# One measurement for two chained norms, row statistics inside the attention, and readers that wait per tile

### Which function is being tuned?

```python
def _layernorm(x, axis=-1, eps=1e-05):
    m = jnp.mean(x, axis=axis, keepdims=True)
    v = jnp.var(x, axis=axis, keepdims=True)
    return (x - m) / jnp.sqrt(v + eps)
...
# _L1_ffn_ref, the decoder layer; its x is a layer norm's result
    def rmsnorm(x, w):
        return x * jax.lax.rsqrt(jnp.mean(x * x, axis=-1, keepdims=True) + EPS) * w
...
    h = x + attention(rmsnorm(x, ln1_w), wq, wk, wv, wo)
    return h + moe(rmsnorm(h, ln2_w), gate_w, w1, w2, w3)
...
    x = x + 0.5 * _L0_ffn_ref(_layernorm(x, axis=-1), ...)    # routed SwiGLU mixture, stage s1
    x = x + _L0_attn_ref(_layernorm(x, axis=-1), ...)         # windowed attention, a0
    x = x + 0.5 * _L0_ffn_ref(_layernorm(x, axis=-1), ...)    # s2
    x = x + 0.5 * _L1_ffn_ref(_layernorm(x, axis=-1), ...)    # decoder layer: attention d1a, mixture d1m
    x = x + _L1_attn_ref(_layernorm(x, axis=-1), ...)         # gated recurrence, rg
    x = x + 0.5 * _L1_ffn_ref(_layernorm(x, axis=-1), ...)    # d2a, d2m
```

### What does the change do?

A decoder layer's two norms become one. The rows are measured once, and the second factor is taken from the first's variance: std2 is the first factor squared times the variance, to which epsilon is added before the second Sqrt; the squared mean of the normalised rows is left out of it. VectorE writes hres tile by tile, and ScalarE scales each tile as it arrives. In the stage behind an attention the row statistics are taken inside the attention's last group, one tile behind each tile's output. Readers on TensorE wait per pair of tiles. The decoder's value projection uses PSUM banks 4 to 7 instead of 2 and 3.

```diff
+        self.std2, self.rstd2 = self.stats[:, :, 0], self.stats[:, :, 1]
...
+    def part(self, tiles):
+
+        return self.done, self.turns * NT // 2 + -(-tiles // 2)
+
+    def row_stats(self, t):
+        i = self.core.nc.vector.bn_stats(self.core.stats[:, t, :], self.src[:, t, :])
+        if t == NT - 1:
+            i.then_inc(self.stats_done, 1)
 
     def vector(self, dve):
         c, v = self.core, self.core.nc.vector
-        dve.wait_ge(*self.src_ready)
-        for t in range(NT):
-            i = v.bn_stats(c.stats[:, t, :], self.src[:, t, :])
-        i.then_inc(self.stats_done, 1)
-        dve.wait_ge(self.stats_done, self.nth + 1)
+        if not self.measured_early:
+            dve.wait_ge(*self.src_ready)
+            for t in range(NT):
+                self.row_stats(t)
+        dve.wait_ge(self.stats_done, self.measured + 1)
         for t in range(NT):
             i = v.bn_aggr(c.mv[:, t, :], c.stats[:, t, :])
         i.then_inc(self.aggr_done, 1)
-        dve.wait_ge(self.aggr_done, self.nth + 1)
-        if self.gain is None:
+        dve.wait_ge(self.aggr_done, self.measured + 1)
+        if self.gain is None or self.first is not None:
             v.tensor_scalar(c.var[:, :], c.mv[:, :, 1], LN_EPS, None, ALU.add).then_inc(self.var_ready, 1)
         else:
             v.tensor_tensor(c.std[:, :], c.mv[:, :, 0], c.mv[:, :, 0], ALU.mult).then_inc(self.square_done, 1)
...
         dve.wait_ge(self.std_ready, self.nth + 1)
         v.reciprocal(c.rstd[:, :], c.std[:, :]).then_inc(self.rstd_ready, 1)
         dve.wait_ge(self.rstd_ready, self.nth + 1)
-        for t in range(NT if self.gain is None else 0):
-            v.tensor_scalar(self.rows[:, t, :], self.src[:, t, :], c.mv[:, t, 0:1], c.rstd[:, t:t + 1],
-                            ALU.subtract, ALU.mult).then_inc(self.xn_ready, 1)
-        for j in range(NT // 2 if self.turned else 0):
+        if self.first is not None:
+            v.tensor_tensor(c.std2[:, :], c.rstd[:, :], c.rstd[:, :], ALU.mult).then_inc(self.square_done, 1)
+            dve.wait_ge(self.square_done, self.squares + 1)
+            v.tensor_tensor(c.std2[:, :], c.std2[:, :], c.mv[:, :, 1], ALU.mult).then_inc(self.square2_done, 1)
+            dve.wait_ge(self.square2_done, self.pairs + 1)
+            v.tensor_scalar(c.var[:, :], c.std2[:, :], LN_EPS, None, ALU.add).then_inc(self.var_ready, 1)
+        for t in range(NT if self.gain is None or self.first is not None else 0):
+            to = self.rows if self.first is None else self.first
+            v.tensor_scalar(to[:, t, :], self.src[:, t, :], c.mv[:, t, 0:1], c.rstd[:, t:t + 1],
+                            ALU.subtract, ALU.mult).then_inc(self.xn_ready if self.first is None else self.kept_ready, 1)
+            if self.first is not None and t == 0:
+                dve.wait_ge(self.std_ready, self.nth + 2)
+                v.reciprocal(c.rstd2[:, :], c.std2[:, :]).then_inc(self.rstd_ready, 1)
+        for j in range(NT // 2):
             dve.wait_ge(self.hi_ready, self.turns * NT // 2 + j + 1)
...
         s.activation(c.std[:, :], c.var[:, :], ACT.Sqrt).then_inc(self.std_ready, 1)
-        if self.gain is not None:
+        src, rstd = self.src, c.rstd
+        if self.first is not None:
+            src, rstd = self.first, c.rstd2
+            act.wait_ge(self.var_ready, self.nth + 2)
+            s.activation(c.std2[:, :], c.var[:, :], ACT.Sqrt).then_inc(self.std_ready, 1)
+            act.wait_ge(self.rstd_ready, self.nth + 2)
+        elif self.gain is not None:
             act.wait_ge(self.rstd_ready, self.nth + 1)
-            for t in range(NT):
-                s.activation(self.rows[:, t, :], self.src[:, t, :], ACT.Copy,
-                             scale=c.rstd[:, t:t + 1]).then_inc(self.xn_ready, 1)
-        for j in range(NT // 2 if self.turned else 0):
+        for t in range(NT if self.gain is not None else 0):
+            if self.first is not None:
+                act.wait_ge(self.kept_ready, self.pairs * NT + t + 1)
+            s.activation(self.rows[:, t, :], src[:, t, :], ACT.Copy,
+                         scale=rstd[:, t:t + 1]).then_inc(self.xn_ready, 1)
+        for j in range(NT // 2):
...
     def tensor(self, pe):
         c = self.core
-        for t in range(NT if self.turned else 0):
-            pe.wait_ge(self.xn_ready, self.nth * NT + t + 1)
+        for t in range(NT):
+            pe.wait_ge(self.xn_ready, self.turns * NT + t + 1)
             for k in range(KC):
                 at = k * 2 * P + (t % 2) * P
...
     def logits(self, pe):
         c, nc = self.core, self.core.nc
-        pe.wait_ge(*self.norm.ready)
         pe.wait_ge(self.weight_split, 2)
         for t in range(NT):
+            pe.wait_ge(*self.norm.part(t + 1))
...
+    V_BANK, V_BANKS = 4, 4
...
-        pe.wait_ge(*self.norm.ready)
 
         def project(item):
             g, parity, t = item
+            if self.rope and self.opening(g) and t < 3:
+                pe.wait_ge(*self.norm.part((2, 4, NT)[t]))
+            if not self.rope and self.opening(g) and t < 2:
+                pe.wait_ge(self.v_rows_ready, self.stage * NT + NT - 1 + t)
             if t == 0:
                 pe.wait_ge(self.wqkv_split, self.PARTS * (g + 1))
...
         def project_v(t):
             if t == 0:
                 pe.wait_ge(self.wv_split, self.stage + 1)
-            ge(pe, self.v_rows_ready, self.stage * NT + t - 1)
+            pe.wait_ge(*self.norm.part(t + 1))
+            if t >= self.V_BANKS:
+                pe.wait_ge(self.v_rows_ready, self.stage * NT + t - self.V_BANKS + 1)
             for k in range(KC):
-                i = product(nc, c.psum[:, self.T_BANK + t % 2, :], c.xnT[:, k, t * P:(t + 1) * P], self.w_v[:, k, :],
+                i = product(nc, c.psum[:, self.V_BANK + t % self.V_BANKS, :], c.xnT[:, k, t * P:(t + 1) * P], self.w_v[:, k, :],
...
             act.wait_ge(self.v_proj, self.stage * NT + t + 1)
-            a.activation(self.v_rows[t * 2 // NT][:, t % (NT // 2), :, :], c.psum[:, self.T_BANK + t % 2, :].rearrange("p (g n) -> p g n", n=self.d),
+            a.activation(self.v_rows[t * 2 // NT][:, t % (NT // 2), :, :], c.psum[:, self.V_BANK + t % self.V_BANKS, :].rearrange("p (g n) -> p g n", n=self.d),
...
                     dve.wait_ge(self.o_ready, m_g * NT + m + 1)
                     v.tensor_tensor(self.dst[:, m, :], c.psum[:, self.O_BANK, 0:C], self.dst[:, m, :],
                                     ALU.add).then_inc(self.o_used, 1)
+                    if self.next_norm and left == 0 and m_g is g:
+                        dve.wait_ge(self.o_used, m_g * NT + m + 1)
+                        self.next_norm.row_stats(m)
...
         halves = [(q, half) for q in range(NR) for half in range(2)]
         for n, (q, half) in enumerate(halves):
+            if n < 2:
+                pe.wait_ge(*self.norm.part((n + 1) * NT // 2))
...
-        def add(name, src, gain, make):
-            norm = Norm(core, name + "_norm", src, stages[-1].ready, gain)
-            prev = [stage for stage in stages if not isinstance(stage, Norm)][-1]
+        def add(name, src, gain, make, first=None):
+            prev = stages[-1]
+            norm = Norm(core, name + "_norm", src, prev.ready, gain, first)
+            if isinstance(prev, Attention):
+                prev.next_norm, norm.measured_early = norm, True
...
         def decoder(name):
-            stages.append(Norm(core, name + "_rows", core.x, stages[-1].ready, rows=core.hres))
-            add(name + "a", core.hres, core.gain1, lambda n, norm, prev: Attention(
-                core, n, att1, norm, prev, core.hres, G1, D1, core.causal, False))
+            add(name + "a", core.x, core.gain1, lambda n, norm, prev: Attention(
+                core, n, att1, norm, prev, core.hres, G1, D1, core.causal, False), first=core.hres)
```

More of the change, by code:

```diff
@@ L107, in __init__ @@
         self.raw = self.keep("raw", [P, 2, 2048])
-        self.norms = self.rms_norms = self.turned_norms = 0
+        self.std2, self.rstd2 = self.stats[:, :, 0], self.stats[:, :, 1]
+        self.norms = self.rms_norms = self.turned_norms = self.norm_pairs = self.measured = 0
         self.families = {}
@@ L112, in __init__ @@
         self.norm_sems = [self.sem("norm_" + n) for n in
-                          "stats aggr square var std rstd xn xnT hi done".split()]
+                          "stats aggr square var std rstd xn xnT hi done kept square2".split()]
     def keep(self, name, shape, dt=F32):
@@ L152, with __init__ @@
 class Norm:
[L156 to L162, removed]
+    def __init__(self, core, name, src, src_ready, gain=None, first=None):
+        self.core, self.src, self.src_ready, self.gain, self.first = core, src, src_ready, gain, first
+        self.rows, self.measured_early = core.xn, False
+        self.measured, self.nth, self.squares, self.turns = core.measured, core.norms, core.rms_norms, core.turned_norms
+        self.pairs = core.norm_pairs
```

(17 more changed lines are left out.)

### Where does the old version spend its time?

One profiled execution on the slowest core, in us unless ns is written; L12 is line 12 of the kernel. 1 busy time (PEld: TensorE's weight loads), 2 busy tenths in 40 slices (PEclk: granted clock), 3 DMA queues, 4 the chain that ended last, 5 costly groups with the idle time before them and its releaser, 6 DMA issues.

```text
span 2151.1 us, 33789 instructions
## 1 busy us (share of the span) xinstructions
PE 1786.2 (83%) x10700; PEld 1520.8 (71%) x10700; DVE 1200.9 (56%) x2633; ACT 961.3 (45%) x2799; POOL 1101.9 (51%) x820
## 2 busy tenths in 40 slices
PE   2995899977948999996399994975999999549996
PEld 2895788967846777775288883754777777448886
DVE  5546787766465777776233326035677777523333
ACT  1342445532426777775033324052776776313332
POOL 7625554458045555644678722113555544486932
PEclk9998999988979999998599996986999999769998
DMA  7241000013320000010344422000000001134522
GB/s 226 94 140 54 1 26 11 21 46 105 116 57 13 25 13 12 17 39 28 102 160 152 155 62 59 0 1 8 25 13 12 24 5 40 59 124 133 184 69 74
DMA packets 111636, 134.98 MB, mean 63 GB/s; under 512 B 20112, under 2 KB 97424, under 8 KB 111248
## 3 DMA queue, kind: packets, MB, share of 16 engines
q1 hardware_dynamic: 86128, 98.35, 14.5%
q10 hardware_dynamic: 19232, 18.09, 2.5%
q0 software_dynamic: 6144, 16.79, 2.5%
HBM read 105.67 MB, written 27.53 MB: 62 GB/s over the span
## 4 chain that ended last, share of the span: by engine, by line
PE 56%; DVE 19%; ACT 13%; issue 6%; POOL 3%; DMA 1%; ACTq 1%; DVEq 0%; SPq 0%; POOLq 0%
PE psum L76 17%; PE psum L78 15%; PE psum L77 15%; ACT d2a_pr L1283 3%; ACT d1a_pr L1283 3%; PE psum L1523 2%; DVE d1a_pT_lo L1371 2%; DVE d2a_pT_lo L1371 2%; POOL scattered L436 2%; DVE x L462 1%; DVE stats L174 1%; PE psum L1159 1%; DVE d2a_kT_lo L1327 1%; DVE d1a_kT_lo L1327 1%; ACT d2a_kT_hi L1255 1%
## 5 line engine op out<-in xcount | busy, mean ns | idle before, releaser
L1039 POOL TENSOR_TENSOR d2a_pr<-d2a_pr,d2a_col 128x512 f32<-128x512 f32 x64 | 93.9, 1468 | 156.0 <-DVE d2a_col L1396 156.0
L1039 POOL TENSOR_TENSOR d1a_pr<-d1a_pr,d1a_col 128x512 f32<-128x512 f32 x64 | 93.9, 1467 | 154.4 <-DVE d1a_col L1396 154.4
L233 PE MATMUL psum<-ident,xn 128*128 128x128 f32 x128 | 31.4, 426 | 124.4 <-DVE xn L192 67.5
L1283 ACT ACTIVATE d1a_pr<-psum,d1a_col 128x128 f32<-128x128 f32 (+1 forms) x256 | 104.1, 419 | 36.4 <-DVE d1a_col L1377 35.6
L1283 ACT ACTIVATE d2a_pr<-psum,d2a_col 128x128 f32<-128x128 f32 (+1 forms) x256 | 104.1, 419 | 36.4 <-DVE d2a_col L1377 35.6
L233 PEld LDWEIGHTS psum<-ident,xn 128*128 128x128 f32 x128 | 23.6, 214 | 130.8 <-ACT xn L214 57.6
L1628 DVE TENSOR_TENSOR d1m_hf<-psum,d1m_relu 128x512 f32<-128x512 f32 x46 | 31.8, 692 | 149.0 <-ACT d1m_relu L1574 149.0
L1628 DVE TENSOR_TENSOR d2m_hf<-psum,d2m_relu 128x512 f32<-128x512 f32 x46 | 31.8, 692 | 148.7 <-ACT d2m_relu L1574 148.7
L1488 POOL TENSOR_TENSOR d2m_wts_lo<-raw,d2m_wts_hi 128x2048 fp32r<-128x2048 f32 x24 | 110.4, 4599 | 1.9
L1488 POOL TENSOR_TENSOR d1m_wts_lo<-raw,d1m_wts_hi 128x2048 fp32r<-128x2048 f32 x24 | 110.4, 4598 | 1.9
L1039 POOL TENSOR_TENSOR a_pr<-a_pr,a_col 128x512 f32<-128x512 f32 (+1 forms) x32 | 46.9, 1467 | 114.2 <-DVE a_col L1396 114.2
(11 more groups left out here) (545 smaller groups left out, 7231.1 us busy)
## 6 DMA issues: line engine op xcount, KB each, us to landing
raw<-in_L_ffn_w SPq DMA_DIRECT2D x48, 1024.0 KB
s_xg<-scattered SPq DMA_DIRECT2D x46, 128.0 KB, 2.3
mixed<-s_y SPq DMA_DIRECT2D x46, 128.0 KB, 1.7
raw<-in_L_ffn_wq SPq DMA_DIRECT2D x16, 256.0 KB, 2.9
raw<-in_L_ffn_wo SPq DMA_DIRECT2D x16, 256.0 KB, 2.7
d1m_xg<-scattered ACTq DMA_DIRECT2D x23, 128.0 KB, 2.1
mixed<-d1m_y ACTq DMA_DIRECT2D x23, 128.0 KB, 1.7
d2m_xg<-scattered ACTq DMA_DIRECT2D x23, 128.0 KB, 2.1
```

Of the source, the lines that this page charges most:

```text
L233: i = c.nc.tensor.transpose(c.psum[:, t // 2, at:at + P], self.rows[:, t, k * P:(k + 1) * P], c.ident[:, :])
L1039: gp.tensor_tensor(p, p, self.col[:, u % self.SLOTS, 3, :].unsqueeze(2).broadcast_to([P, HG, k]), ALU.mult).then_inc(self.p_ready, 1)
L1283: i = a.activation(self.pr[:, slot, h, 0:k], scores[:, h, :], ACT.Exp, scale=self.scale if self.rope else 1.0, bias=self.col[:, slot, 1, h ...
```

### How long did it take before?

| quantity | value |
|---|---|
| time, median of 3 runs | 2150.99 us (2147.43 to 2152.15) |
| profiled execution, its own time | 2153.64 us |
| its span | 2151.1 us |
| PE busy | 1786.2 us (83%) |
| DVE busy | 1200.9 us (56%) |
| ACT busy | 961.3 us (45%) |
| POOL busy | 1101.9 us (51%) |
| mean granted TensorE clock | 0.921 |
| chain that ended last | PE 56%, DVE 19%, ACT 13%, issue 6%, POOL 3% |

### What happened to the run time?

The kernel now needs 1.6% less time.

The changed kernel takes 2116.53 us (median; 2115.51 to 2119.62) beside 2151.57 us before (2147.43 to 2153.33): 35.0 us less, a ratio of 0.9842 with a 95% interval of 0.9825 to 0.986.

A forecast was written before the change was run, and what follows sets the result against it. No engine was held short of throughput; serial passages where TensorE waits were the bound. Terms of 16.6, 3.6, 7.6 and 1 us sum to 28.8, taken as 28, giving 2123 us, range 2108 to 2137.

The forecast's parts named there:

- three other stages: s1, s2 and the windowed attention: router 1 us in s1, 2.2 in s2 plus 1.2 for statistics, 1 in the attention.
- the serial passage ahead of each decoder attention: Between two stages, VectorE and ScalarE normalise eight row tiles while TensorE waits; 8.3 us a layer saved, 16.6 for two.
- three small operations: In the decoder layers' norm, operations of about 0.2 us come instead of the second statistics pass (2.72 us) and its aggregate.
- The norm and router of the decoder mixtures: Behind each decoder attention: 1.2 us saved by early statistics and about 2.2 us by logits starting after one pair.
- the early statistics: After each of three attentions 2.73 us of statistics leave the chain; 1.2 us net each, 3.6 in all.
- the waits per pair: Four routers start logits one pair after the normalisation instead of four: about 2.2 us in three, 1 in the first, 7.6.
- The routers of the two SwiGLU mixtures: In s1 and s2, logits start after one pair: 1 us in s1, about 2.2 in s2, plus 1.2 for statistics there.
- The windowed attention: The windowed attention stage was to gain 1 us.
- The recurrence: Gains nothing: behind its norm the chain runs through VectorE's weight splits, 5.44 us in one.
- The feared loss: Last groups stall VectorE and TensorE's granted clock falls 2%, adding some 36 us, ending near 2159 us; slower had chance 0.03.

### Why was the prediction right, and where its terms were wrong?

The prediction was a gain of 28 us, to 2123 us with 2108 to 2137; measured were 2116.5 us, a gain of 35.0. The direction and the main cause were right, the smaller terms were not. Part of the nearness is luck: the passages that the edits shortened give 28.7 us where the forecast terms add up to 28.8, but as 18.1 and 10.7 us where 16.6 and 6.8 were forecast, with nothing for the 5.4 us that were put on three other stages.

- **The main cause: the serial passage ahead of each decoder attention.** The prediction put it at 8.3 us a layer. From the end of the stage before to the first evacuated value rows it fell from 24.31 to 15.93 us in the first layer and from 24.31 to 14.64 in the second, 18.1 us together. Undoing parts alone split it: with hres measured anew and nothing overlapped the passage grew by 6.0 us, of which 2.4 came with the overlap undone alone; with the readers waiting for all pairs it grew by 2.3 us. That is 3.6 + 2.4 + 2.3 = 8.3 us, the predicted sum, although one of the three small operations that were put at about 0.2 us took 0.84. The extra 1.3 us in the second layer is TensorE's first products at 0.23 us each instead of 0.43, the higher of its two granted levels (2.4 against 1.2 GHz; the mean granted clock of the passage was 0.58 against 0.50). In another execution of the same kernel the first layer had the higher level and the second the lower one, so this is not the change's.
- **The norm and router of the decoder mixtures: right in direction, wrong in parts, and too small.** The prediction took 1.2 us for the early statistics and 2.2 for the waits per pair, 3.4 a layer. From the end of the attention to the scatter (GpSimd's transfer of rows to their experts, for which the router gives the places) the time fell from 32.20 us to 27.40 and 26.35. The two parts do not add up. With the statistics put back behind the attention the passage was 29.91 us, and with readers that wait for all pairs 27.40: beside late statistics the waits per pair were worth 2.3 us, beside early ones nothing in the first layer, and the early statistics were worth 4.8 us where readers waited for all pairs and 2.5 where they waited per pair.

  The step that failed is the assumption that this passage belongs to VectorE and TensorE alone. GpSimd begins to split the first expert's weights when the attention ends and needs 19.4 us for it. Before the change a product and a sum of eight elements a partition, ahead of the norm's factor, took 3.09 and 1.80 us and ended with GpSimd's split and cast; after it they took 0.81 and 0.18, having come when only GpSimd's first cast was in the way, but a subtraction in the router took 3.91 us and ended 0.08 us after the last split. Time gained ahead of the wait was given back in it. With the last cast and split moved behind the scatter the subtraction took 0.23 us and the scatter came 23.7 us behind the attention in both layers; that kernel took 2110.6 us. The Trainium skill states the mechanism: its page "SBUF — State Buffer", section "SBUF: two separate sides", says that a VectorE operation with two SBUF inputs and a GpSimd operation that reads SBUF exclude each other for a whole instruction. The trace agrees: the waiting operation ended 0.02 to 0.09 us after GpSimd's in the six pairs read.

  In the second layer the logits ended 12.4 us behind the attention instead of 15.0, in a passage with a mean granted clock of 0.58 instead of 0.53; there the subtraction waited for GpSimd's last cast and a later product for the split, and the scatter came 1.05 us sooner. Another execution of the same kernel had 26.35 us in the first layer, and two kernels with the same router 27.4 in the second, so this 1.05 us is not the change's either.
- **The routers of the two SwiGLU mixtures: counted at 4.4 us (3.4 of it in s2), worth nothing up to their scatters.** These are the stages s1 and s2. In s1 the router's slots were ready earlier, by these lines of the chains of waits before and after (start us, us):

```profile
54.34 1.51 DVE s_r_slots L374
```

```profile
51.40 0.30 DVE s_r_slots L404
```

  But GpSimd was splitting weights until the same time in both kernels, and the scatter stands behind that in its queue. Its timeline before, then after:

```profile
58.12 1.39 POOL L577 TENSOR_TENSOR s_we_lo<-raw,s_we_hi 88x512 fp32r<-88x512 f32 x1
59.69 1.35 POOL L436 DMA_INDIRECT scattered<-xn,s_r_slots  x1 [0.18 <-issue]
```

```profile
58.34 1.27 POOL L607 TENSOR_TENSOR s_we_lo<-raw,s_we_hi 88x512 fp32r<-88x512 f32 x1
59.78 1.23 POOL L466 DMA_INDIRECT scattered<-xn,s_r_slots  x1 [0.18 <-issue]
```

  In s2 the logits ended 4.8 us earlier and the scatter came 0.3 us later, again right behind a split. The prediction read TensorE's wait as the last one and did not ask what else holds the scatter.
- **The windowed attention: predicted 1 us, measured none.** Its first rotation came 1.2 us earlier (191.47 to 190.27 us), and its end at the same time (460.2 us); what took the time back was not followed.
- **The recurrence: predicted none.** It took 151.08 us before, and 150.19 and 152.80 in two executions after; nothing can be put down to the change.
- **What the total hides.** The passages to the value rows and to the decoder mixtures' scatters give 28.7 us. In the profiled executions 6.0 us more came from s2 behind its scatter, which took 120.27 us before and 114.25 after, but 118.77 in another execution of the same kernel and 120.06 in a kernel that differs from it in the decoder layers alone. The stretch of 114.25 us had a mean granted clock of 0.96 and its chain of waits ended through GpSimd's gathers of rows; that of 118.77 had 0.93 and ended through TensorE's products. So some 6 us of the measured 35.0 are not accounted for by the edits, and 4.5 of these come and go with unaltered code; why s2 varies stays open. That other execution took 2124.05 us as a whole, 27.5 us below the median before. Of the 17 us that the kernel whose readers wait for all pairs lost, 4.7 were seen to be the wait's, 2.3 went with the clock's level, and 10 lie in other passages and stay open.
- **The feared loss**, a lower granted clock, did not come: 0.921 before and 0.923 after on the mean. Nor did statistics in the last groups stall the decoder attentions: from the first value rows to the end they took 360.66 and 362.97 us before, 361.43 and 362.16 after. The four banks for the value projection show no gain there either.

### What carries over to other kernels?

When a serial passage between stages is shortened, ask for each landmark behind it which engine's queue holds it: an earlier result is worth nothing to a scatter that stands behind another engine's weight splits. An operation on a few elements that takes microseconds is waiting; compare its end with the ends of GpSimd's operations, and move the long operation to where VectorE does not wait for it. Two savings ahead of the same wait do not add up, so price them together. A sum over passages by landmark shows which of the measured gain the edits explain, and another profile of the same kernel shows how much of it is not theirs.

### What did the runs show of the hardware?

- VectorE's operations with two SBUF inputs, on 8 or 64 elements a partition, took 1.8 to 3.9 us beside GpSimd's 2,048-element casts (1.89 us) and splits (4.5 us), and 0.17 to 0.24 us without them. In the pairs read they ended 0.02 to 0.09 us after the GpSimd operation.
- The level of TensorE's clock behind like pauses was not fixed: the first value products of the two decoder layers ran at 0.43 and 0.23 us in one execution, and another execution of the same kernel had 0.23 in the first layer and the passages' lengths the other way round.
- Two profiled executions of one kernel differed by 7.0 us (2109.86 to 2116.85 us at the last addition), 4.5 of them in s2 behind its scatter and 2.6 in the recurrence.
